# Products with v for two query tiles at once, and new slots for products and outputs

**Trace summary.** How to read it: one execution, slowest core, us unless ns; L and a number is a source line. 1 busy time by engine, 2 the same in 40 slices (tenths; PEclk the granted TensorE clock), 3 DMA queues, 4 the chain that set the end, 5 groups by cost and what they waited for, 6 DMA issues and landing times.

```text
span 1123.8 us, 30257 instructions
## 1 busy us (share of the span) xinstructions
PE 1095.1 (97%) x11742; PEld 812.3 (72%) x11742; DVE 937.5 (83%) x2939; ACT 761.9 (68%) x1107; POOL 640.2 (57%) x377
## 2 busy tenths in 40 slices
PE   6799999999999999999999999999999999999998
PEld 4466677776877777786777768777686777768777
DVE  6687888888888888888888888888888888888896
ACT  5866576676767667676776767667676766766762
POOL 2345765465565655655555556456564655645674
PEclk9999999999999999999999999999999999999999
DMA  5387679788798979778898877979798896887885
GB/s 192 65 155 127 122 132 156 141 148 143 150 141 135 157 133 156 138 137 157 126 163 128 164 128 141 159 134 154 133 157 142 127 171 123 137 143 137 148 152 122
DMA packets 582508, 159.40 MB, mean 142 GB/s; under 512 B 574048, under 2 KB 580320, under 8 KB 582368
## 3 DMA queue, kind: packets, MB, share of 16 engines
q1 hardware_dynamic: 582368, 157.49, 80.0%
HBM read 12.71 MB, written 2.10 MB: 13 GB/s over the span
## 4 chain that ended last, share of the span: by engine, by line
PE 93%; DVE 4%; issue 1%; ACT 1%; DMA 1%; SPq 0%; DVEq 0%; ACTq 0%
PE m_ps L503 14%; PE s_ps L626 10%; PE s_ps L628 10%; PE s_ps L627 10%; PE z_ps L574 8%; PE z_ps L575 8%; PE z_ps L576 8%; PE m_ps L514 7%; PE o_ps L576 3%; PE o_ps L574 3%; PE o_ps L575 3%; PE o_ps L639 1%; PE o_ps L641 1%; PE o_ps L640 1%; PE z_ps L639 1%; PE z_ps L641 1%
## 5 line engine op out<-in xcount | busy, mean ns | idle before, releaser
L467 POOL TENSOR_TENSOR p_lo<-prob,p_hi 128x1280 f16<-128x1280 f32 (+15 forms) x256 | 573.1, 2253 | 439.6 <-ACT p_hi L757 439.6
L768 ACT ACTIVATE prob<-s_ps,exp_bias,c_score 128x1280 f32<-128x1280 f32 (+15 forms) x256 | 322.7, 1260 | 91.4 <-DVE exp_bias L960 91.3
L576 PE MATMUL z_ps<-pt_hi,v_lo 128*128 128x128 f16 x1600 | 281.2, 219 | 0.0
L575 PE MATMUL z_ps<-pt_lo,v_hi 128*128 128x128 f16 x1600 | 281.2, 219 | 0.0
L574 PE MATMUL z_ps<-pt_hi,v_hi 128*128 128x128 f16 x1600 | 281.1, 219 | 0.0
L757 ACT CAST p_hi<-prob 128x1280 f16<-128x1280 f32 (+15 forms) x256 | 279.7, 1092 | 1.6
L944 DVE TENSOR_REDUCE max_left<-s_ps 128x1 f32<-128x1024 f32 (+7 forms) x240 | 232.9, 970 | 33.5 <-PE s_ps L628 30.7
L626 PE MATMUL s_ps<-k_hi,q_hi 128*128 128x512 f16 (+3 forms) x640 | 222.3, 347 | 2.7 <-issue 2.7
L627 PE MATMUL s_ps<-k_lo,q_hi 128*128 128x512 f16 (+3 forms) x640 | 222.3, 347 | 0.0
L628 PE MATMUL s_ps<-k_hi,q_lo 128*128 128x512 f16 (+3 forms) x640 | 219.8, 347 | 0.0
L574 PEld LDWEIGHTS z_ps<-pt_hi,v_hi 128*128 128x128 f16 x1600 | 157.5, 98 | 9.2 <-issue 0.2
(11 more groups left out here) (162 smaller groups left out, 2168.7 us busy)
## 6 DMA issues: line engine op xcount, KB each, us to landing
w_raw<-in_weights SPq DMA_DIRECT2D x16, 512.0 KB, 4.4
pt_hi<-p_hi SPq DMA_TRANSPOSE x256, 3.8
pt_lo<-p_lo SPq DMA_TRANSPOSE x256, 3.7
acc<-in_L_attn_x SPq DMA_DIRECT2D x4, 512.0 KB, 7.0
f_raw<-in_L_ffn_factors SPq DMA_DIRECT2D x1, 2048.0 KB, 9.0
out_x<-f_raw SPq DMA_DIRECT2D x16, 128.0 KB, 1.8
bias_row<-in_L_ffn_bias SPq DMA_DIRECT2D x1, 128.0 KB, 8.9
```

Of the source, the lines that this page charges most:

```text
L467: nc.gpsimd.tensor_tensor(out=p_lo[:, p_place(k), columns(k)], in0=prob[:, p_place(k), columns(k)], in1=p_hi[:, p_place(k), columns(k)], o ...
L575: mm(z_bank(k), v_hi[:, hp, b, :], pt_lo[:, pt, b0 + b, :], start=False, stop=False)
L576: last = mm(z_bank(k), v_lo[:, hp, b, :], pt_hi[:, pt, b0 + b, :], start=False, stop=(b == n - 1))
L768: nc.scalar.activation(prob[:, p_place(k), columns(k)], s_ps[:, :, :].rearrange("p b n -> p (b n)")[:, b0 * BANK:b0 * BANK + w], ACT.Exp, ...
```

**Old kernel.**

| What | Before |
|---|---|
| Time, median of 3 runs | 1126.09 us (1125.44 to 1127.45) |
| Profiled execution: its own time, its span | 1125.72 us, 1123.8 us |
| TensorE busy | 1095.1 us (97%), 11742 matmuls |
| TensorE weight loads | 812.3 us (72%), 11742 |
| VectorE, ScalarE, GpSimd busy | 937.5 us (83%), 761.9 us (68%), 640.2 us (57%) |
| Granted TensorE clock | 0.998 |
| Products with v (L574 to L576) | 3 x 2176 matmuls of 128 columns |
| Last 34 us of the span | TensorE 28.71 us busy, VectorE 24.28, ScalarE 11.52 |

**Reference program.**

```python
def attn(x, W_K, W_Q, W_V, W_O):
    k, q, v = (einsum('ihd,bpd->biph', W, x) for W in (W_K, W_Q, W_V))
    scores = einsum('biph,biqh->biqp', k, q)
    masked = scores * mask - 1e10 * (1 - mask)
    attn = softmax(masked / sqrt(d_head), axis=-1)
    z = einsum('biqp,biph->biqh', attn, v)
    return einsum('df,bqf->bqd', W_O, z_flat)

x = x + attn(layernorm(x), W_K, W_Q, W_V, W_O)
x = x + einsum('btd,rde->bte', layernorm(x), factors) / sqrt(8) + bias
```

**Patch.** The products with v of 15 of the 16 heads are made for two tiles at once: in each four slots (k to k + 3) tiles k + 1 and k + 3 form one group and k and k + 2 another. In each group one tile has one key block more than the other. For the blocks that both need, one matmul has 256 moving columns, 128 from each tile by a strided view of the transposed buffers; for the last block of the longer tile it has 128. The first half of the products of (k, k + 2) runs in slot k + 6, all those of (k + 1, k + 3) in slot k + 7, the second half of (k, k + 2) in slot k + 8; the outputs of the two groups follow in slots k + 8 and k + 9. z_hi, z_lo and the waits go by group. The last head goes tile by tile, with its products in slot k + 5 and outputs in slot k + 6. The row statistics of the second layer norm follow the normaliser instead of preceding z, and its rows are taken in the order in which outputs are added.

```diff
-    LAG_HI, LAG_PV, LAG_OUT = 1, 6, 7
+    LAG_HI = 1
+    RAMP_SLOTS = 6
...
+    QUAD, LAG_QUAD, LAG_LAST, ONE_BY_ONE = 4, 4, 5, 16
+    assert max(LAG_QUAD + 2, LAG_LAST) < T_SLOTS
+    GROUPS, VALUES_IN, OUTPUT_IN = [], {}, {}
+
+    def add_group(tiles, parts, slot_out):
+
+        for slot, a, b, of in parts:
+            VALUES_IN.setdefault(slot, []).append((len(GROUPS), a, b, of))
+        OUTPUT_IN.setdefault(slot_out, []).append(len(GROUPS))
+        GROUPS.append(tiles)
+
+    for k in range(0, TILES - ONE_BY_ONE, QUAD):
+        at = k + LAG_QUAD
+        add_group((k + 1, k + 3), [(at + 3, 0, 1, 1)], at + 4)
+        add_group((k, k + 2), [(at + 2, 0, 1, 2), (at + 4, 1, 2, 2)], at + 5)
+    for k in range(TILES - ONE_BY_ONE, TILES):
+        at = k + LAG_LAST
+        add_group((k,), [(at, 0, 1, 2), (at, 1, 2, 2)], at + 1)
+    SLOTS = TILES + LAG_LAST + 1
+    GROUP_OF = {k: n for n, group in enumerate(GROUPS) for k in group}
+    ENDING_IN = {slot: n for slot, parts in VALUES_IN.items() for n, a, b, of in parts if b == of}
+    ADDED = [k for group in GROUPS for k in group]
+    ADDED_IN = {k: slot for slot, groups in OUTPUT_IN.items() for n in groups for k in GROUPS[n]}
+    FFN_ROWS = [tile_of(k) for k in ADDED[TILES - QT:]]
...
+    def added(n):
+        return sum(len(g) for g in GROUPS[:n + 1])
+    def multiplied(k):
+        return 1 + max(GROUP_OF[k], GROUP_OF[k ^ 1])
+    LN2_GROUPS = [(i, i + 2) for i in range(0, QT - 2, 2)] + [(QT - 2, QT - 1), (QT - 1, QT)]
+    LN2_IN = {}
+    for n, (a, b) in enumerate(LN2_GROUPS):
+        LN2_IN.setdefault(ADDED_IN[ADDED[TILES - QT + b - 1]], []).append(n)
+    FFN_IN = {}
+    for i, slot in enumerate(i + 8 for i in range(QT)):
+        FFN_IN.setdefault(TILES - QT + slot, []).append(i)
+        assert TILES - QT + slot > ADDED_IN[ADDED[TILES - QT + i]]
...
-        z_hi = sb("z_hi", [P, 2, P], F16)
-        z_lo = sb("z_lo", [P, 2, P], F16)
+        z_hi = sb("z_hi", [P, 2, 2, P], F16)
+        z_lo = sb("z_lo", [P, 2, 2, P], F16)
...
-        def z_bank(k):
-            return zo_ps[par(k)][:, 0:P]
-        def o_bank(k):
-            return zo_ps[par(k)][:, P:P + D]
+        def z_bank(n):
+            return zo_ps[n % 2][:, 0:len(GROUPS[n]) * P]
+        def o_bank(n, i):
+            return zo_ps[n % 2][:, 2 * P:2 * P + D] if i == 0 else zo_ps[n % 2][:, 0:D]
...
-                        sp.wait_ge(pv_done, tiles(old))
+                        sp.wait_ge(pv_done, multiplied(old))
...
-            def values(k, part):
-                if not exists(k):
-                    return
-                hp, pt, n = hpar(k), t_place(k), tile_of(k) + 1
-                b0 = columns(k).start // P
-                if part == 0:
-                    pe.wait_ge(pt_hi_ready[k % T_SLOTS], transposed(k))
-                    pe.wait_ge(pt_lo_ready[k % T_SLOTS], transposed(k))
-                    if k % QT == 0:
-                        pe.wait_ge(piece_hi_done, split_by_act(after("v", head_of(k), NC - 1)))
-                        pe.wait_ge(piece_lo_done, after("v", head_of(k), NC - 1))
-                    if exists(k - 2):
-                        pe.wait_ge(acc_added, tiles(k - 2))
-                for b in (range(0, n // 2), range(n // 2, n))[part]:
-                    mm(z_bank(k), v_hi[:, hp, b, :], pt_hi[:, pt, b0 + b, :], start=(b == 0), stop=False)
-                    mm(z_bank(k), v_hi[:, hp, b, :], pt_lo[:, pt, b0 + b, :], start=False, stop=False)
-                    last = mm(z_bank(k), v_lo[:, hp, b, :], pt_hi[:, pt, b0 + b, :], start=False, stop=(b == n - 1))
-                if part == 1:
+            def values(n, a, b, of):
+
+                group = GROUPS[n]
+                long, hp = larger(group), hpar(group[0])
+                blocks = tile_of(long) + 1
+                at = [t_place(k) * (QT + 1) + columns(k).start // P for k in group]
+                hi, lo = (x[:, :, :, :].rearrange("p a b q -> p (a b) q") for x in (pt_hi, pt_lo))
+                if a == 0:
+                    for k in group:
+                        pe.wait_ge(pt_hi_ready[k % T_SLOTS], transposed(k))
+                        pe.wait_ge(pt_lo_ready[k % T_SLOTS], transposed(k))
+                    if min(group) % QT < 2:
+                        pe.wait_ge(piece_hi_done, split_by_act(after("v", head_of(group[0]), NC - 1)))
+                        pe.wait_ge(piece_lo_done, after("v", head_of(group[0]), NC - 1))
+                    if n >= 2:
+                        pe.wait_ge(acc_added, added(n - 2))
+                for j in range(a * blocks // of, b * blocks // of):
+                    if len(group) == 2 and j < blocks - 1:
+                        to, cols = z_bank(n), slice(at[0] + j, at[1] + j + 1, at[1] - at[0])
+                    else:
+                        i = group.index(long)
+                        to, cols = z_bank(n)[:, i * P:(i + 1) * P], slice(at[i] + j, at[i] + j + 1)
+                    mm(to, v_hi[:, hp, j, :], hi[:, cols, :], start=(j == 0), stop=False)
+                    mm(to, v_hi[:, hp, j, :], lo[:, cols, :], start=False, stop=False)
+                    last = mm(to, v_lo[:, hp, j, :], hi[:, cols, :], start=False, stop=(j == blocks - 1))
+                if b == of:
                     last.then_inc(pv_done, 1)
...
-            def output(ko):
-                if not exists(ko):
-                    return
-                pe.wait_ge(z_hi_ready, tiles(ko))
-                pe.wait_ge(z_lo_ready, tiles(ko))
-                zp, h = par(ko), head_of(ko)
-                mm(o_bank(ko), z_hi[:, zp, :], wo_part(w_hi, h), start=True, stop=False)
-                mm(o_bank(ko), z_hi[:, zp, :], wo_part(w_lo, h), start=False, stop=False)
-                mm(o_bank(ko), z_lo[:, zp, :], wo_part(w_hi, h), start=False, stop=True).then_inc(out_full, 1)
+            def outputs(n):
+                pe.wait_ge(z_hi_ready, n + 1)
+                pe.wait_ge(z_lo_ready, n + 1)
+                zp, h = n % 2, head_of(GROUPS[n][0])
+                for i in range(len(GROUPS[n])):
+                    mm(o_bank(n, i), z_hi[:, zp, i, :], wo_part(w_hi, h), start=True, stop=False)
+                    mm(o_bank(n, i), z_hi[:, zp, i, :], wo_part(w_lo, h), start=False, stop=False)
+                    last = mm(o_bank(n, i), z_lo[:, zp, i, :], wo_part(w_hi, h), start=False, stop=True)
+                last.then_inc(out_full, 1)
...
-                values(k - LAG_PV, 0)
-                output(k - LAG_OUT)
-                values(k - LAG_PV, 1)
-                if ffn_step_of(k) is not None:
-                    ffn_step(ffn_step_of(k))
+                parts = VALUES_IN.get(k, ())
+                for part in parts[:-1]:
+                    values(*part)
+                for n in OUTPUT_IN.get(k, ()):
+                    outputs(n)
+                for part in parts[-1:]:
+                    values(*part)
+                for i in FFN_IN.get(k, ()):
+                    ffn_step(i)
...
-            def accumulate(ko):
-                if not exists(ko):
-                    return
-                dve.wait_ge(out_full, tiles(ko))
-                dve.wait_ge(out_scale_ready, tiles(ko))
-                t = tile_of(ko)
-                v.scalar_tensor_tensor(acc[:, t, :], o_bank(ko), out_scale[:, ko % 8:ko % 8 + 1], acc[:, t, :],
-                                       ALU.mult, ALU.add).then_inc(acc_added, 1)
-                if head_of(ko) == H - 1:
-                    dve.wait_ge(acc_added, tiles(ko))
-                    row_stats(ko % QT, t, QT + ko % QT)
-                    second_variances(ko + LAG_OUT)
-
-            def z_parts(kh, kv):
-                zp = par(kv)
-                if exists(kv):
-                    dve.wait_ge(pv_done, tiles(kv))
-                    v.tensor_scalar(z_hi[:, zp, :], z_bank(kv), z_down(tile_of(kv)), None, ALU.mult).then_inc(z_hi_ready, 1)
+            def accumulate(n):
+                dve.wait_ge(out_full, n + 1)
+                dve.wait_ge(out_scale_ready, tiles(max(GROUPS[n])))
+                for i, ko in enumerate(GROUPS[n]):
+                    t = tile_of(ko)
+                    v.scalar_tensor_tensor(acc[:, t, :], o_bank(n, i), out_scale[:, ko % QT:ko % QT + 1], acc[:, t, :],
+                                           ALU.mult, ALU.add).then_inc(acc_added, 1)
...
+            def z_parts(n, kh):
+                zp = n % 2
+                z, size = z_bank(n).rearrange("p (t q) -> p t q", q=P), len(GROUPS[n])
+                dve.wait_ge(pv_done, n + 1)
+                v.tensor_scalar(z_hi[:, zp, 0:size, :], z, z_down(n), None, ALU.mult).then_inc(z_hi_ready, 1)
+                reciprocals(kh)
+                dve.wait_ge(z_hi_ready, n + 1)
+                v.scalar_tensor_tensor(z_lo[:, zp, 0:size, :], z, z_down(n), z_hi[:, zp, 0:size, :],
+                                       ALU.mult, ALU.subtract).then_inc(z_lo_ready, 1)
...
-                accumulate(k - LAG_OUT)
```

(117 more changed lines are left out.)

**Estimate beforehand.** TensorE was taken to set the time, so only its time counts if no new wait appears. From 1126.1 us, 5.7 for merged matmuls and 0.5 for the last head gave about 1119.9; predicted 1120.0 us, range 1115.5 to 1125.0.

**Effect.** About level: a run takes 0.5% more time than it did.

| | Before | After |
|---|---|---|
| Median of the runs timed together | 1125.78 us (6 runs, 1125.43 to 1127.45) | 1131.45 us (6 runs, 1129.77 to 1133.40) |
| Profiled execution: time, span | 1125.72, 1123.8 us | 1133.40, 1131.3 us |
| Matmuls | 11742 | 8862 |
| TensorE busy | 1095.1 us | 1097.6 us |
| TensorE weight loads busy | 812.3 us | 773.5 us |

The ratio of after to before is 1.005, 95% interval 1.0037 to 1.0062. The change made the kernel slower by half a per cent.

What follows compares the result with a forecast made beforehand.

Steps and rivals of the forecast that it cites:

- TensorE bounds the kernel, and a matmul costs 1.6 to 2.4 ns beyond its columns: Products with v in 15 heads: 2880 fewer matmuls on TensorE save 4.6 to 6.8 us, middle 5.7.
- The uneven slots bring no new wait: Between scores of tiles 15 and 14, TensorE has 0.3 us less work; the exponential ends about 1 us before they start.
- The other side: Uneven slots: if each group of four tiles waited 0.25 us, 60 groups cost 15 us, giving 1135; slower by over 0.2%: 0.09.
- The last head gains 0.5 us by its earlier slots: Last head, still tile by tile: products and outputs one slot sooner gain 0.5 of TensorE's 5.3 us idle.
- VectorE saves fixed cost on z, off the path: VectorE's work on z: some fixed cost saved, off the path; no size given.

**Why the prediction was wrong.**

The main cause: TensorE came to wait for VectorE in three of the 16 slots of each head (a slot is the work for one query tile). In slot 2 the products wait for acc, the running sum of the outputs: two additions (0.87 us) stand together there, where one of 0.47 stood. In slots 5 and 12 the outputs wait for z, which is now copied for 256 columns (0.42 + 0.42 us), behind two additions in the one and behind the low part of v in the other. At those places TensorE has too little work left. The gaps are 0.33 us ahead of the products of slot 2, 0.27 ahead of the outputs of slot 5 and 0.18 ahead of those of slot 12. With all of them a steady head has 0.85 us of gaps where it had 0.20. That is 0.65 us more against the 0.46 that the merge saves, and the head went from 66.23 to 66.40 us. The number that shows it: with only VectorE's order altered, so that acc and z come sooner there, the head fell to 65.90 us and the kernel from 1131.45 to 1125.96, while the same order in the kernel before left its head at 66.23 (1126.38 us).

Point by point:

- *TensorE bounds the kernel, and a matmul costs 1.6 to 2.4 ns beyond its columns.* Right, near the upper end. It was said that 2880 fewer matmuls save 4.6 to 6.8 us; the line through the figures used there, 55.8 and 215.6 ns, gives 2.5 ns and 7.3 us, a small slip. With the groups and slots kept and only the merge taken back, a steady head grew from 66.40 to 66.84 us, so the merge is worth 0.44 us a head or 6.6 us, and that kernel took 1139.03 us. The Trainium skill, in "TensorE: Matmul & The Clock Gate", section "Wait — 56ns, not 53.3ns?", gives the columns over 2.4 GHz and about 2.5 ns per matmul at the full clock; the trace of the changed kernel agrees, with 55.8 ns for 128 columns and 215.8 for 512. The 256-column step is 109.2 ns, on that line, also with the strided operand.
- *The uneven slots bring no new wait: "That should still fit".* This is the step that failed. The prediction looked at the banks of the scores and at the transposes, where there was indeed room, and not at the two short chains in which VectorE stands between two pieces of TensorE's own work: products, z, outputs, and outputs, acc, next products. The slots without the merge cost 0.61 us a head (66.84 against 66.23), 9 us over 15 heads.
- *The other side: each four tiles wait 0.25 us, 1135 us.* The kind of loss was near, its size was 0.65 us a head in place of 1.0, and what TensorE waited for was VectorE's acc and z rather than the exponential or the transposes.
- *The last head gains 0.5 us by its earlier slots.* Wrong. From its start to the end it took 89.90 us in place of 88.96. With its old slots put back it took 89.83, so the slots are not the reason. Its gaps add up to about 1.5 us more: six stand ahead of products that wait for acc, 3.3 us in all, where one of 0.37 us stood, while three ahead of outputs that wait for z, 1.7 us in all, are gone. Why VectorE's additions come too late there was not settled.
- *VectorE saves fixed cost on z, off the path.* It saves (924.6 us busy in place of 937.5), but less work in all does not help where its results are wanted sooner in bigger lots.
- *Nothing was said of the clock.* In the profiled execution the first head holds two stretches of about 3.4 us at 1.2 GHz in place of 2.4. The kernel with VectorE's order altered from the second head on has only one of them in its profile, and its first head took 73.87 us in place of 75.57. So a stretch costs about 1.7 us, and the two make most of the 4.04 us by which the first two heads are longer. The kernel before has such a step too, in 8 of its 19 executions timed beside that kernel (1127.3 to 1127.6 us at a mean clock of 0.995, in place of 1125.4 to 1125.9 at 0.997 to 0.998). By its times, the changed kernel shows two steps in two of six executions and one in three. Whether its slots make them more likely was not tested.

The sum for lowest against lowest, 1129.77 - 1125.43 = 4.3 us: 15 x 0.17 = 2.6 for the steady difference of each grouped head, 0.9 in the last head, 0.4 ahead of the first scores, 0.3 in the first two heads beyond the clock, and 0.2 outside the profiled span (1133.40 - 1131.3 against 1125.72 - 1123.8), 4.4 by these roundings; the terms are from one execution of each kernel. The medians differ by 1.3 us more, as the median execution of the changed kernel stands one step of 1.7 us above its lowest and that of before 0.35 us above its own.

**What to carry to other kernels.**

When work is merged into bigger lots, follow each result through the other engine and back: ask what TensorE has left to do between handing out a lot and needing it back, not only whether that engine is busy less. Try the order of the helping engine's queue before moving TensorE's own work; here it gave back 5.5 us, while moving three pieces of TensorE's work cost 17 us. Look at the stages at both ends as well: the order that freed the steady heads put 1.35 us on the last one. Measure such losses by the distance between starts and by the period of a repeated stage, because matmul durations overlap and cover gaps up to about 0.16 us.

**What the runs showed of the hardware.**

Of the 0.85 us of gaps per head in the changed kernel only 0.29 appeared as idle time: a 256-column matmul is recorded with 0.27 us and the next starts 0.109 us after it, so 0.16 us of a wait behind it is hidden in "busy". The page of the profile shows TensorE at 97% before and after. The Trainium skill says in "Perfetto Trace Analysis", section "Identifying the Most-Contended Engine", that matmul busy time is a poor measure of how near a kernel is to its bound; this case agrees: in a steady head the busy time went from 66.23 to 66.11 us, while 192 matmuls and 0.46 us of steps went away.

Two blocks of 128 moving columns read from places apart (one from each tile) cost no more than 256 in a row: 109.2 ns against 108.9 to 109.0 for the outputs' 256-column steps in the same trace.
